# Block-diagonal keys and values placed by small DMA transfers, and later inputs fetched pair by pair

### What does this kernel compute?

```python
def block(x, ctx, Wc, bc, gate_w, gate_up, down, merge_groups, dominant):
    q, k, v = heads16(layernorm(x)), groups4(ctx), groups4(ctx)
    probs = softmax(einsum('bghsd,bgtd->bghst', q, k) / 4)
    x = x + merge(einsum('bghst,bgtd->bghsd', probs, v)) @ Wc.T + bc
    h = layernorm(x)
    top_val, top_idx = top_k(softmax(h @ gate_w.T), 8)          # 32 experts
    w = einsum('tk,tkg->tg', top_val / sum(top_val), one_hot(merge_groups[top_idx], 8))
    gate, up = split(einsum('th,goh->tgo', h, gate_up[dominant]))    # 8 groups, 96 wide
    return x + einsum('tg,tgh->th', w, einsum('tgi,ghi->tgh', silu(gate) * up, down[dominant]))
```

### What does the change do?

KT and VB are filled by DMA. ScalarE now makes one copy of the transposed keys into a new tile KR (128 x 256), and SyncE issues four transfers a pair from KR to KT, one for each group of 32 rows, 128 pieces of 256 bytes each. The values go from device memory to VB directly in four transfers a pair, 256 pieces of 64 bytes each; V2 is gone. In each step SyncE first loads X and CTX of pair i + 4, then waits for the value matmuls of the pair before and issues the value transfers, then waits for KR and issues the key transfers, and last stores the finished pair. The first pair's values and keys are issued behind the weight loads. All transfers are on one queue.

```diff
-    EARLY, MID = 4, 6
+    EARLY = 4
...
-        V2 = sb("V2", [P, B, DK])
+        KR = sb("KR", [P, 2, 2, KEYS], F32R)
...
-            return dict(ln=i + 2, nxt=i + 1, s=i, v=i - 1, o=i - 2, m=i - 3, u=i - 4, d=i - 5)
+            return dict(ld=i + 4, ln=i + 2, nxt=i + 1, s=i, v=i - 1, o=i - 2, m=i - 3, u=i - 4, d=i - 5)
...
+            def load_values(p):
+
+                if not isinstance(p, int) or p > 0:
+                    sp.wait_ge(pv_done, 2 * p)
+                else:
+                    sp.wait_ge(consts_ready, 4)
                 for n in range(2):
-                    sp.dma_start(V2[64 * n:64 * n + 64, 2 * a:2 * b, :], ctx_keys[:, 2 * a:2 * b, :]).then_inc(arrived, 16)
+                    for b in range(2):
+                        sp.dma_start(VB[64 * n:64 * n + 64, NG * b:NG * (b + 1), n, 0:HD],
+                                     ctx_keys[:, bass.ds(2 * p + b, 1), :]
+                                     .rearrange("k b (g d) -> k (b g) d", g=NG)).then_inc(v_in, 16)
+
+            def place_keys(p):
+
+                sp.wait_ge(kr_ready, p + 1)
+                for g in range(NG):
+                    rows = slice(32 * g, 32 * g + 32)
+                    sp.dma_start(KT[rows, :, :, g, :].rearrange("p s b k -> p (s b) k").bitcast(F32),
+                                 KR[rows, :, :, :].rearrange("p s b k -> p (s b) k").bitcast(F32)).then_inc(kt_in, 16)
...
-            load(X, x_rows, EARLY, MID, x_mid)
-            load(CTX, ctx_rows, EARLY, MID, ctx_mid)
             for g in range(G):
                 sp.dma_start(DN_raw[:, :, g * I:(g + 1) * I], down[bass.ds(experts[g], 1), :, :]
                              .rearrange("a (c o) i -> (a o) c i", c=KC)).then_inc(dn_in, 16)
-            load_values(EARLY, PAIRS, v_late)
-            load(X, x_rows, MID, PAIRS, x_late)
-            load(CTX, ctx_rows, MID, PAIRS, ctx_late)
-
-            def step(ln, nxt, s, v, o, m, u, d, prep):
+            load_values(0)
+            place_keys(0)
+
+            def step(ld, ln, nxt, s, v, o, m, u, d, prep):
+                if ld is not None:
+                    if not isinstance(ld, int) or ld > EARLY:
+                        sp.wait_ge(x_in, 16 * (ld - EARLY))
+                        sp.wait_ge(ctx_in_, 16 * (ld - EARLY))
+                    sp.dma_start(X[:, bass.ds(ld, 1), :], x_rows[:, bass.ds(ld, 1), :]).then_inc(x_in, 16)
+                    sp.dma_start(CTX[:, bass.ds(ld, 1), :], ctx_rows[:, bass.ds(ld, 1), :]).then_inc(ctx_in_, 16)
+                if v is not None and s is not None:
+                    load_values(s)
+                if nxt is not None:
+                    place_keys(nxt)
...
-                    pe.wait_ge(vb_ready, 2 * p + 2)
+                    pe.wait_ge(v_in, 64 * p + 64)
...
-                    pe.wait_ge(kt_ready, s + 1)
+                    pe.wait_ge(kt_in, 64 * s + 64)
...
-            def v_copy(p):
-                for hp in range(2):
-                    rows = slice(64 * hp, 64 * hp + 64)
-                    act.activation(VB[rows, :, hp, 0:HD], V2[rows, bass.ds(2 * p, 2), :]
-                                   .rearrange("p b (g d) -> p (b g) d", g=NG), ACT.Copy).then_inc(vb_ready, 1)
...
-                for g in range(NG):
-                    rows = slice(32 * g, 32 * g + 32)
-                    m = act.activation(KT[rows, :, :, g, :].rearrange("p s b k -> p (s b) k"),
-                                       T[1][rows, 0:2 * P].rearrange("p (a k) -> p a k", k=KEYS), ACT.Copy)
-                m.then_inc(kt_ready, 1)
+                if not isinstance(p, int) or p > 0:
+                    act.wait_ge(kt_in, 64 * p)
+                act.activation(KR[:, :, :, :].rearrange("p s b k -> p (s b k)"), T[1][:, 0:2 * P], ACT.Copy).then_inc(kr_ready, 1)
...
-                if s is not None:
-                    if v is not None:
-                        act.wait_ge(pv_done, 2 * v + 2)
-                    else:
-                        act.wait_ge(v_early, 32)
-                        act.wait_ge(consts_ready, 4)
-                    if first(s, EARLY):
-                        act.wait_ge(v_late, 32)
-                    v_copy(s)
...
-                if first(ln, EARLY):
-                    dve.wait_ge(x_mid, 16)
-                if first(ln, MID):
-                    dve.wait_ge(x_late, 16)
+                if streamed(ln):
+                    dve.wait_ge(x_in, 16 * (ln - EARLY + 1))
...
-                if first(nxt, EARLY):
-                    pool.wait_ge(ctx_mid, 16)
-                if first(nxt, MID):
-                    pool.wait_ge(ctx_late, 16)
+            def step(ld, ln, nxt, s, v, o, m, u, d, prep):
+                if streamed(nxt):
+                    pool.wait_ge(ctx_in_, 16 * (nxt - EARLY + 1))
```

More of the change, by code:

```diff
@@ L47, in xattn_moe_kernel @@
     assert S == 64 and KEYS == 64 and D == 256 and HD == 16 and NH == 16 and B == 2 * PAIRS and E == 32
-    EARLY, MID = 4, 6
-    assert PAIRS > 6
+    EARLY = 4
+    assert PAIRS > 12
     x_rows = x.rearrange("(p b) s d -> (b s) p d", b=2)
@@ L140, in xattn_moe_kernel @@
         ctx_early = sem("ctx_early")
[L141 to L146, removed]
+        x_in = sem("x_in")
+        ctx_in_ = sem("ctx_in_")
+        v_in = sem("v_in")
         bias_in = sem("bias_in")
@@ L209, in xattn_moe_kernel @@
         qt_ready = sem("qt_ready")
-        kt_ready = sem("kt_ready")
+        kr_ready = sem("kr_ready")
+        kt_in = sem("kt_in")
         probs = sem("probs")
@@ L223, in xattn_moe_kernel @@
         cs_ready = sem("cs_ready")
-        vb_ready = sem("vb_ready")
         aw_ready = sem("aw_ready")
@@ L277, in schedule @@
                 at(i)
-            with eng.Fori(0, PAIRS - 2 - FILL) as t:
+            with eng.Fori(0, PAIRS - 4 - FILL) as t:
                 step(**stages(t + FILL), prep=NONE)
-            for i in range(PAIRS - 2, LAST):
+            for i in range(PAIRS - 4, LAST):
                 at(i)
@@ L284, in first, with streamed @@
             return isinstance(p, int) and p == at
+        def streamed(p):
+            return p is not None and (not isinstance(p, int) or p >= EARLY)
         @block.sync
@@ L290, in load @@
                 sp.dma_start(t[:, a:b, :], rows[:, a:b, :]).then_inc(arrived, 16)
-            def load_values(a, b, arrived):
-                for n in range(2):
-                    sp.dma_start(V2[64 * n:64 * n + 64, 2 * a:2 * b, :], ctx_keys[:, 2 * a:2 * b, :]).then_inc(arrived, 16)
+            def load_values(p):
[3 more added lines that the diff above has]
+                    sp.wait_ge(consts_ready, 4)
+                for n in range(2):
+                    for b in range(2):
[8 more added lines that the diff above has]
+                                 KR[rows, :, :, :].rearrange("p s b k -> p (s b) k").bitcast(F32)).then_inc(kt_in, 16)
             load(X, x_rows, 0, EARLY, x_early)
@@ L302, in _ @@
                                   .rearrange("o (g a d) -> o g a d", g=NG, a=2)[:, :, h2, :]).then_inc(wc_in, 16)
-            load_values(0, EARLY, v_early)
             sp.dma_start(GW_raw[:, :], gate_w).then_inc(router_in, 16)
```

### What does the profiler show before the change?

One profiled execution on the slowest core, in us unless ns is written; L12 is line 12 of the kernel. 1 busy time (PEld: TensorE's weight loads), 2 busy tenths in 40 slices (PEclk: granted clock), 3 DMA queues, 4 the chain that ended last, 5 costly groups with the idle time before them and its releaser, 6 DMA issues.

```text
span 451.8 us, 11088 instructions
## 1 busy us (share of the span) xinstructions
PE 420.0 (93%) x3122; PEld 406.6 (90%) x3122; DVE 341.2 (76%) x1179; ACT 293.4 (65%) x850; POOL 198.8 (44%) x299
## 2 busy tenths in 40 slices
PE   0697889999999999999999999999999999999995
PEld 0597889999999999999999999999999999999995
DVE  3768787777887777778877777788777877786762
ACT  2668776777667667676677676766776667654441
POOL 3311255444545454445454544454445444434533
PEclk9859899999999999999999999999999999999998
DMA  5799300000000000000000000000000000000000
GB/s 120 181 215 326 61 2 12 13 0 12 12 12 12 12 12 12 0 12 12 12 12 12 12 12 1 11 12 12 12 12 12 12 8 4 13 12 13 23 13 24
DMA packets 27457, 14.52 MB, mean 32 GB/s; under 512 B 17554, under 2 KB 27442, under 8 KB 27442
## 3 DMA queue, kind: packets, MB, share of 16 engines
q1 hardware_dynamic: 27298, 14.21, 12.6%
q10 hardware_dynamic: 144, 0.13, 0.2%
HBM read 10.14 MB, written 4.19 MB: 32 GB/s over the span
## 4 chain that ended last, share of the span: by engine, by line
PE 67%; issue 10%; ACT 10%; DVE 5%; SPq 3%; DMA 1%; POOL 1%; ACTq 1%; DVEq 1%; POOLq 0%
PE PV L371 11%; PE U L385 8%; PE U L387 8%; PE U L386 8%; PE SB L353 8%; PE T L396 5%; PE T L361 4%; ACT VB L536 3%; PE SB L403 3%; PE SB L404 3%; PE SB L405 3%; ACT KT L550 3%; DVE X L801 2%; PE T L336 2%; ACT X_hi L623 2%
## 5 line engine op out<-in xcount | busy, mean ns | idle before, releaser
L856 POOL TENSOR_TENSOR GW<-GT,WG 128x384 f32<-128x384 f32 x64 | 53.0, 828 | 111.2 <-DVE WG L781 70.8
L385 PE MATMUL U<-WU_hi,X_hi 128*128 128x384 f32 (+1 forms) x256 | 94.7, 370 | 0.0
L387 PE MATMUL U<-WU_hi,X_lo 128*128 128x384 f32 (+1 forms) x256 | 87.3, 341 | 0.0
L386 PE MATMUL U<-WU_lo,X_hi 128*128 128x384 f32 (+1 forms) x256 | 87.0, 340 | 0.0
L828 POOL TENSOR_TENSOR rs<-ag,half 128x1 f32<-128x1 f32 x64 | 35.3, 551 | 113.8 <-DVE ag L646 113.8
L860 POOL TENSOR_TENSOR AW<-AU,GW 128x384 f32<-128x384 f32 x64 | 64.5, 1008 | 17.0 <-DVE AU L680 13.2
L564 ACT ACTIVATE GT<-U 128x192 f32<-128x192 f32 x128 | 42.0, 328 | 42.4 <-PE U L387 42.4
L371 PEld LDWEIGHTS PV<-VB,PT 128*128 128x128 f32 x512 | 65.7, 196 | 0.0
L371 PE MATMUL PV<-VB,PT 128*128 128x34 f32 x512 | 64.3, 271 | 0.0
L556 ACT ACTIVATE PR<-SM 128x512 f32<-128x512 f32 x64 | 40.6, 636 | 29.6 <-DVE SM L672 29.5
L570 ACT ACTIVATE AT_hi<-T 128x384 fp32r<-128x384 f32 x64 | 32.3, 505 | 40.2 <-PE T L396 40.2
(11 more groups left out here) (85 smaller groups left out, 996.8 us busy)
## 6 DMA issues: line engine op xcount, KB each, us to landing
out<-X SPq DMA_DIRECT2D x32, 128.0 KB, 1.7
X<-in_x SPq DMA_DIRECT2D x1, 3328.0 KB, 18.3
V<-in_ctx SPq DMA_DIRECT2D x2, 896.0 KB, 9.8
GU_raw<-in_L_ffn_gate_up_proj SPq DMA_DIRECT2D x8, 192.0 KB, 3.9
CTX<-in_ctx SPq DMA_DIRECT2D x1, 832.0 KB, 17.0
DN_raw<-in_L_ffn_down_proj SPq DMA_DIRECT2D x8, 96.0 KB, 4.0
X<-in_x SPq DMA_DIRECT2D x1, 512.0 KB, 5.9
WC_raw<-in_L_xattn_Wc SPq DMA_DIRECT2D x4, 64.0 KB, 4.3
```

What stands on the lines that cost most here:

```text
L385: pe.matmul(o, X2_hi[:, k, :], WU_hi[:, k, cols], start=(k == 0), stop=False)
L386: pe.matmul(o, X2_hi[:, k, :], WU_lo[:, k, cols], start=False, stop=False)
L387: m = pe.matmul(o, X2_lo[:, k, :], WU_hi[:, k, cols], start=False, stop=(k == KC - 1))
L856: pool.tensor_tensor(GW[:, cols].rearrange("p (g i) -> p g i", i=I), GT[:, cols].rearrange("p (g i) -> p g i", i=I), WG[:, n * h:(n + 1) * ...
```

### How long did it take before?

| what | value |
|---|---|
| measured time, median of 3 | 454.81 us |
| profiled execution, span | 451.8 us |
| TensorE matmul busy, weight load busy | 420.0 us (93%), 406.6 us (90%) |
| VectorE, ScalarE, GpSimd busy | 341.2, 293.4, 198.8 us |
| two steps of the chain, start of the scores | 203.77 and 216.65 us |
| start of the first scores | 12.70 us |
| TensorE's granted clock, 100 to 300 us | 1.00 of full speed |

### What happened to the run time?

Slower: a run takes 34.8% more time than it did.

| kernel | measured time | ratio to before |
|---|---|---|
| before | 454.22 us (median of 4) | |
| after | 611.99 us (median of 4, 611.77 to 614.23) | 1.348, 95% interval 1.344 to 1.352 |

The change makes the kernel 158 us slower. The profiled execution of after spans 609.8 us, that of before 451.8. Here is the head of the page of after: busy times, the span in 40 slices, the chain that ended last.

The account below looks back on a forecast made before the run. The prediction took TensorE to set the pace, with keys arriving by DMA through SyncE's queue delaying its scores. It summed 455 us before, 51 for longer steps and 8 at the start to 514 us, range 480 to 560.

Parts of the forecast that it names:

- the keys' way through the queue: SyncE's queue: keys issued behind four value transfers arrive at 218.3, 1.65 us behind the old start of the scores.
- the clock: TensorE in the steady steps: its clock was expected to stay at the upper level, with no time added.
- the longer wait: TensorE before the scores of each step: keys come 1.65 us later, over 31 steps 51 us.
- the start: First scores, before at 12.70 us: first keys issued behind the weight loads, delay partly hidden, 8 us added.
- The step that failed: TensorE in each step: pauses short, clock at the upper level, work from scores to next key transpose unchanged.
- the price of the issues: SyncE in each step: 0.5 us per value transfer and 0.4 per key transfer, 2.0 + 1.6 us of issuing.
- The landing: Key transfers after their issue: 2.0 us to land with small pieces queued ahead, against 1.7 for a store.
- The gain: ScalarE loses key and value copy work, mostly off the limiting path: at most 0.5 us a step.
- The case for a faster kernel: SyncE issues of about 0.3 us, quick landings: keys before 216.3, 0.4 us saved a step, about 443 us; faster chance 0.05.

### Why was the prediction right in direction and wrong in size?

The main cause: the block-diagonal keys reach KT through four DMA transfers that stand behind four value transfers in SyncE's order, and TensorE's scores wait for them. SyncE needs 5.46 us to issue the eight (300.66 to 306.12), so the scores start 6.99 us after the value matmuls end instead of 3.99; the pause this leaves (3.26 us) lowers TensorE's clock as well. At the start the first keys wait behind the weight loads. With the keys copied by ScalarE again, and all the rest of the change kept, the kernel took 439.8 us, against 612.0 with the change and 455.2 before. With the key transfers merely issued ahead of the value transfers it took 499.3 us.

- That the keys' way through the queue would end last and make the kernel slower held. The forecast of 514 us and the range up to 560 did not: 612 us was measured. Three terms were too small: the clock was put at nothing and cost 44 us, the longer wait was put at 1.65 us a step and was 3.0, and the start was put at 8 us and was 15.1.
- The step that failed is that TensorE's pauses would be short, its clock would stay at the upper level and its work from the scores on would be unchanged. In one typical step the pause is 3.26 us, and the clock then stands at 0.50 of full speed (1.2 GHz) while the scores and the transposes behind them run: 10.19 us from the scores to the end of the value matmuls, against 8.89 before. With 24 unused transposes put into the pause the keys came no sooner, the clock stayed at 1.00, that stretch took 8.88 us, and the kernel took 567.8 us: 44 us of the loss were the clock. The Trainium skill, page "TensorE: Matmul & The Clock Gate", section "HAM oscillation — how this bites in real kernels", describes the same pattern: a wait for a DMA in each tile lets the clock fall, and each next tile starts slow. The trace of the changed kernel agrees in that the clock falls once in each of its last 26 steps. It differs in where: in some steps the eight score matmuls still take 1.22 us, and the clock falls about 1 us after they began. With the key transfers issued first the pause was 0.98 us and the clock stayed up; what a pause between that and the 2.9 to 3.4 us of these 26 steps would do, once in each step, no run shows.
- The second miss is the price of the issues. They were taken as 0.5 us for a value transfer and 0.4 for a key transfer, 3.6 us in all. They took 0.68 and 0.66 with the short gaps in each group, 5.46 us for all eight. The landing was over-priced in turn: 2.0 us after the last issue had ended, where the scores started 1.34 us after it. Net, the scores come 3.0 us later, not 1.65. The trace of the kernel before had 0.34 us for the issue of a store, but 0.59 and 0.66 for transfers of many pieces, and those were the ones to take for all eight. The Trainium skill, page "DMA: Bandwidth & Descriptors", section "Issuing engines are not separate DMA queues", says that the time to start a DMA is usually small beside the DMA itself. For these small transfers the measurement decides otherwise: each key issue takes about 0.6 of the 1.9 us from its start to the landing, and four in a row take 2.63 us.
- The third miss is the start: 8 us were added for first keys issued behind the weight loads, on the ground that part of the delay is hidden. The first scores moved from 12.70 to 27.82 us, by 15.1. With the keys copied by ScalarE they started at 12.35.
- The sum with measured terms: 15.1 us at the start; 24.3 in the first six steps (from 62.3 to 86.6 us); 117.2 in the other 25, each by 3.0 us of waiting and, on the mean, 1.7 us of slower work, which was gone when the pause was filled. That is 156.6 of the 158.0 us between the two profiled executions.
- The gain was put at up to 0.5 us a step from ScalarE's relief. That was sound in size: with only the keys put back the step fell from 12.88 to 12.33 us. In the kernel before, the chain that ended last ran from ScalarE's key copies through the value copies and one more copy (X_hi) to the addition by VectorE that the scores waited for; without the value copies this addition came 0.54 us earlier. They were not taken out alone. In the full change the gain can't be seen, as the keys come later than that addition. The case for a faster kernel, 443 us, took this gain and left out the later start that the forecast itself counted.
- The value transfers, with 64-byte pieces, were harmless by themselves. They harmed only through their place: the same transfers behind the keys give back 112.7 us, and bulk loads with ScalarE copies in their place gave only 3.8 us more (495.5 against 499.3 us, one run each).

### What carries over to other kernels?

A copy that an engine makes on chip and hands to the next engine (four key copies, 1.54 us here) has a longer way as a DMA: each small transfer costs its issue (about 0.65 us here), in series with all that stands ahead of it on that engine, and then a landing (1.9 us from the start of its issue). Move copies to DMA whose reader comes late in the step (the values here, with which the kernel ran 3% faster), keep those whose reader waits (the keys), and issue what is waited for first. When a new wait on TensorE is priced, add what its clock does after it: here 44 us hung on it. Whether the keys could have been hidden by issuing them from another engine, or by a second buffer of KT, wasn't tried.

### What was not expected of the hardware?

- A pause of 2.9 to 3.4 us on TensorE, once a step, was accompanied each time by a stretch of work at 1.2 GHz; the same kernel with a pause of 0.98 us a step, or with the pause filled to all but 0.70 us, was granted 1.00 throughout the steady part.
- The time to issue one transfer did not follow its bytes, nor the number and size of its pieces: 0.34 us for 128 KB of X in 128 pieces of 1 KB and also for 32 KB of CTX in 128 pieces of 256 bytes, but about 0.6 (median 0.61) for 32 KB of keys in 128 pieces of 256 bytes, and about 0.6 for 16 KB of values in 256 pieces of 64 bytes. X and CTX have one piece in each of 128 rows, the keys four in each of 32, the values four in each of 64; which property counts wasn't tried.
- A transfer from SBUF to SBUF (keys, 1.9 us to landing) was no quicker than one of the same 32 KB from device memory (CTX 1.8), and little quicker than values (2.2) and X (2.1).
